# A gated-LoRA and Taylor-attention kernel: who makes the fp16 high copies of the gated values

### What is the reference?

```python
def mole(x, W, b, A, Bm, Rw):          # 3 experts (e) of rank 8 (r)
    gates = softmax(einsum('bsd,de->bse', x, Rw))
    base = einsum('bsd,dh->bsh', x, W) + b
    z = einsum('bsd,edr->ebsr', x, A)
    zg = z * transpose(gates, (2, 0, 1))[..., None]   # the gated values
    return base + (1 / 8) * einsum('ebsr,erh->bsh', zg, Bm)

def ffn(x):                             # 128 -> 512 -> 128
    return mole(relu(mole(x, W1, b1, A1, B1, R1)), W2, b2, A2, B2, R2)

# x: 32 sequences x 256 tokens x 128, fp32
x = x + 0.5 * ffn(layernorm(x))
x = x + taylor_attention(layernorm(x))  # 16 heads, second-order feature map, causal
x = x + 0.5 * ffn(layernorm(x))
```

### What was edited?

In rounds of two sequences, `gates` ends with `zg` and signals `gated`; ScalarE copies `zg` to both high blocks of the strip, and signals `zs_hi_act`; VectorE waits for that and subtracts the high part for the low block. In the two rounds of one sequence VectorE still makes both high blocks from `ze` and the reciprocals. In ScalarE's list the copy is put after the exponentials of the round, or some places behind them. Some waits move with it, and TensorE gets three warm-up matmuls in attention.

```diff
 
+    def zs_both(self, r):
+
+        return self.zs_sb[:, r, 0:len(self.rounds[r]), :, :, 0:ER].rearrange("p i t k c -> p (i t) k c")[:, :, 0:3:2, :]
+
...
-            e.tensor_tensor(zg, ze, rec.broadcast_to([P, n * ST, ER]), ALU.mult)
-            self.chain.after(e.tensor_tensor(zs[:, :, 0:3:2, :], ze.unsqueeze(2).broadcast_to([P, n * ST, 2, ER]),
-                                             rec.unsqueeze(3).broadcast_to([P, n * ST, 2, ER]), ALU.mult))
-            self.chain.wait(e)
+            e.tensor_tensor(zg, ze, rec.broadcast_to([P, n * ST, ER]), ALU.mult).then_inc(self.gated, 1)
+
+        def zs_hi(r):
+            n = len(self.rounds[r])
+            ze = self.ze[:, r, 0:n, :, :].rearrange("p i t c -> p (i t) c")
+            rec = self.sm[:, r, 0:n, :].rearrange("p i t -> p (i t)").unsqueeze(2).unsqueeze(3)
+            e.tensor_tensor(self.zs_both(r), ze.unsqueeze(2).broadcast_to([P, n * ST, 2, ER]),
+                            rec.broadcast_to([P, n * ST, 2, ER]), ALU.mult).then_inc(self.zs_hi, 1)
+
+        def zs_lo(r):
+            n = len(self.rounds[r])
+            zs = self.zs_sb[:, r, 0:n, :, :, 0:ER].rearrange("p i t k c -> p (i t) k c")
+            zg = self.zg[:, r, 0:n, :, :].rearrange("p i t c -> p (i t) c")
             e.tensor_tensor(zs[:, :, 1, :], zg, zs[:, :, 0, :], ALU.subtract).then_inc(self.zs, 1)
...
+        def zs_hi(r):
+            n = len(self.rounds[r])
+            zg = self.zg[:, r, 0:n, :, :].rearrange("p i t c -> p (i t) c")
+            e.activation(self.zs_both(r), zg.unsqueeze(2).broadcast_to([P, n * ST, 2, ER]), ACT.Copy).then_inc(self.zs_hi_act, 1)
...
             dve.wait_ge(ff1.exps, 1)
             f1.gates(0)
+            dve.wait_ge(ff1.zs_hi_act, 1)
+            f1.zs_lo(0)
             dve.wait_ge(x_in[3], 16)
...
             dve.wait_ge(ff1.exps, 2)
             f1.gates(1)
-            dve.wait_ge(ff1.xT_hi, 4)
+            dve.wait_ge(ff1.zs_hi_act, 2)
+            f1.zs_lo(1)
             f1.xT_lo(3)
...
             dve.wait_ge(ff1.exps, 3)
             f1.gates(2)
+            dve.wait_ge(ff1.zs_hi_act, 3)
+            f1.zs_lo(2)
             dve.wait_ge(ff1.done_pool, 1)
...
             dve.wait_ge(ff1.exps, 4)
             f1.gates(3)
-            dve.wait_ge(att.q_hi_act, 1)
+            dve.wait_ge(ff1.zs_hi_act, 4)
+            f1.zs_lo(3)
             a.q_rest(0, 0)
...
             dve.wait_ge(ff2.exps, 1)
             f2.gates(0)
+            dve.wait_ge(ff2.zs_hi_act, 1)
+            f2.zs_lo(0)
             dve.wait_ge(att.out_ps, 3)
...
             dve.wait_ge(ff2.exps, 2)
             f2.gates(1)
+            dve.wait_ge(ff2.gated, 2)
+            dve.wait_ge(ff2.zs_hi_act, 2)
+            f2.zs_lo(1)
             dve.wait_ge(ff2.z2_ps, 2)
             f2.logits(2)
             dve.wait_ge(ff2.exps, 3)
             f2.gates(2)
+            dve.wait_ge(ff2.gated, 3)
+            dve.wait_ge(ff2.zs_hi_act, 3)
+            f2.zs_lo(2)
             dve.wait_ge(ff2.zsT_ps, 4)
             f2.zsT(1, 3)
-            dve.wait_ge(ff2.h_hi, 5)
             f2.h_lo(2, 0)
             dve.wait_ge(ff2.h_hi, 6)
             f2.h_lo(2, 1)
...
             f2.gates(3)
+            f2.zs_hi(3)
+            dve.wait_ge(ff2.zs_hi, 1)
+            f2.zs_lo(3)
             dve.wait_ge(ff2.z2_ps, 4)
             f2.logits(4)
             dve.wait_ge(ff2.y_ps, 1)
             f2.residual(1)
             dve.wait_ge(ff2.exps, 5)
             f2.gates(4)
+            f2.zs_hi(4)
+            dve.wait_ge(ff2.gated, 5)
+            dve.wait_ge(ff2.zs_hi, 2)
+            f2.zs_lo(4)
             dve.wait_ge(ff2.y_ps, 2)
             f2.residual(0)
...
             act.wait_ge(ff1.logits, 1)
             f1.exps(0)
+            act.wait_ge(ff1.gated, 1)
+            f1.zs_hi(0)
             zero_values(0)
             act.wait_ge(second_there, 16)
             act.activation(m.w2h[:, :, :], second_in[:, :, 0:YW], ACT.Copy, scale=WS).then_inc(w2_hi, 1)
...
             f1.exps(1)
             act.wait_ge(ff1.xT_ps, 4)
             f1.xT_hi(3)
+            act.wait_ge(ff1.gated, 2)
+            f1.zs_hi(1)
             act.wait_ge(att_there, 16)
             act.activation(m.awh[:, :], aw_in[:, :], ACT.Copy, scale=WS).then_inc(aw_hi, 1)
...
             act.wait_ge(ff1.logits, 3)
             f1.exps(2)
+            act.wait_ge(ff1.gated, 3)
+            f1.zs_hi(2)
             act.wait_ge(ff1.y_ps, 1)
             f1.y_out(0)
             act.wait_ge(ff1.h_ps, 5)
@@ -1228,6 +1275,8 @@
...
             f1.exps(3)
             act.wait_ge(att.q_ps, 1)
             a.q_hi(0, 0)
+            act.wait_ge(ff1.gated, 4)
+            f1.zs_hi(3)
             act.wait_ge(att.k_ps, 1)
             a.k_hi(0)
...
             f2.exps(0)
             act.wait_ge(att.sums_ps, 16)
             a.sums(3, 0)
+            act.wait_ge(ff2.gated, 1)
+            f2.zs_hi(0)
             act.wait_ge(ff2.zsT_ps, 1)
             f2.zsT(1, 1)
...
             act.wait_ge(ff2.logits, 2)
             f2.exps(1)
+            act.wait_ge(ff2.gated, 2)
+            f2.zs_hi(1)
             act.wait_ge(ff2.logits, 3)
             f2.exps(2)
             act.wait_ge(ff2.zsT_ps, 3)
             f2.zsT(1, 2)
             act.wait_ge(ff2.h_ps, 5)
             f2.h_hi(2, 0)
+            act.wait_ge(ff2.gated, 3)
+            f2.zs_hi(2)
             act.wait_ge(ff2.h_ps, 6)
             f2.h_hi(2, 1)
             act.wait_ge(ff2.h_ps, 7)
@@ -1501,6 +1556,7 @@
...
             pe.wait_ge(att.squares, 1)
             a.q_hi(1)
             a.q_lo(1)
+            warm_up(3, 5)
             pe.wait_ge(att.xn, 2)
             a.xT(2)
             pe.wait_ge(att.squares, 3)
...
             pe.wait_ge(att.sums_act, 4)
             a.ytok(3)
+            pe.wait_ge(ff2.gated, 1)
             pe.wait_ge(ff2.zs, 1)
             f2.zsT(1, 1)
...
             pe.wait_ge(ff2.zs, 3)
             f2.zsT(1, 3)
-            pe.wait_ge(ff2.h_hi, 5)
             f2.second_hi(2, 0, True)
             pe.wait_ge(ff2.zsT_dve, 2)
```

More of the change, by code:

```diff
@@ L155, in __init__ @@
         self.exps = sem("exps")
+        self.gated = sem("gated")
+        self.zs_hi = sem("zs_hi")
+        self.zs_hi_act = sem("zs_hi_act")
         self.zs = sem("zs")
@@ L225, in gates @@
             zg = self.zg[:, r, 0:n, :, :].rearrange("p i t c -> p (i t) c")
-            zs = self.zs_sb[:, r, 0:n, :, :, 0:ER].rearrange("p i t k c -> p (i t) k c")
             self.chain.after(e.tensor_reduce(sm, self.ex[:, r, 0:n, :, :], AX.X, ALU.add))
@@ L255, in residual @@
                                    op0=ALU.mult, op1=ALU.add).then_inc(self.done, 1)
-        ops.xT_lo, ops.logits, ops.gates, ops.zsT, ops.h_lo, ops.residual = xT_lo, logits, gates, zsT, h_lo, residual
+        ops.xT_lo, ops.logits, ops.gates, ops.zs_hi, ops.zs_lo = xT_lo, logits, gates, zs_hi, zs_lo
+        ops.zsT, ops.h_lo, ops.residual = zsT, h_lo, residual
         return ops
@@ L279, in y_out @@
                          scale=0.5 / (WS * WS)).then_inc(self.y_read, 1)
-        ops.xT_hi, ops.exps, ops.zsT, ops.h_hi, ops.y_out = xT_hi, exps, zsT, h_hi, y_out
+        ops.xT_hi, ops.exps, ops.zs_hi, ops.zsT, ops.h_hi, ops.y_out = xT_hi, exps, zs_hi, zsT, h_hi, y_out
         return ops
```

### What did one profiled run look like?

The page is one execution under the profiler, slowest core; times in us unless marked ns, Lnnn a source line. Parts: engine busy times, 40 slices in busy tenths (PEclk is TensorE's granted clock), DMA queues, the critical chain, the costliest instruction groups (busy, mean ns, idle before and its releaser), DMA issues.

```text
span 88.6 us, 2653 instructions; the slowest of 8 cores (87.7 to 88.6 us)
## 1 busy us (share of the span) xinstructions
PE 78.2 (88%) x1053; PEld 56.5 (64%) x1053; DVE 71.0 (80%) x257; ACT 61.4 (69%) x120; POOL 39.1 (44%) x102
## 2 busy tenths in 40 slices
PE   4997869999998676989999999999999999999820
PEld 1336657898794433555585557566769899889510
DVE  4478797999999996996990869769778999879960
ACT  6385489668575979988989999896651864257410
POOL 4630218003333068899699676999800311000030
PEclk9999999999999999999999999999999999999996
DMA  1889200000000000000000000000000000000042
GB/s 52 157 212 279 99 4 7 0 0 0 0 11 0 0 0 0 4 0 7 0 7 0 0 0 7 0 0 11 0 0 7 0 0 0 0 7 0 0 138 98
DMA packets 1964, 2.46 MB, mean 28 GB/s; under 512 B 224, under 2 KB 1600, under 8 KB 1952
## 3 DMA queue, kind: packets, MB, share of 16 engines
q1 hardware_dynamic: 1952, 2.29, 9.5%
HBM read 1.77 MB, written 0.52 MB: 26 GB/s over the span
## 4 chain that ended last, share of the span: by engine, by line
PE 37%; DVE 28%; POOL 13%; ACT 8%; DMA 6%; SPq 3%; issue 2%
PE ps L533 18%; PE ps L299 16%; DMA x_sb<-inputs 6%; POOL G L522 6%; DVE hl L249 5%; POOL G_last L522 5%; ACT G L499 4%; DVE ql L441 2%; ACT G_last L499 2%; POOL ff_rs L119 2%; DVE ff_zg L238 2%; DVE ff_zs_sb L239 2%; DVE ff_zs_sb L242 2%; DVE ff_bn L84 2%; PE ps L322 1%
## 5 line engine op out<-in xcount | busy, mean ns | idle before, releaser
L499 ACT ACTIVATE G<-ps 128x1024 f32<-128x1024 f32 x16 | 16.0, 1036 | 1.6 <-PE ps L533 1.6
L119 POOL TENSOR_TENSOR ff_rs<-ff_ve,neg_half 128x2 f32<-128x2 f32 x8 | 6.1, 761 | 16.5 <-DVE ff_ve L92 16.4
L290 POOL TENSOR_TENSOR x_sb<-x_sb,y_sb 128x256 f32<-128x256 f32 x5 | 3.6, 725 | 21.1 <-ACT y_sb L278 21.1
L522 POOL TENSOR_SCALAR_AFFINE_SELECT G<-G 128x256 f32<-128x256 f32 x32 | 11.9, 406 | 2.1 <-ACT G L499 2.1
L522 POOL TENSOR_SCALAR_AFFINE_SELECT G_last<-G_last 128x256 f32<-128x256 f32 x32 | 11.9, 407 | 0.8 <-ACT G_last L499 0.8
L275 ACT ACTIVATE hh<-ps 128x512 f16<-128x512 f32 x16 | 9.3, 599 | 2.3 <-PE ps L299 2.0
L249 DVE SCALAR_TENSOR_TENSOR hl<-ps,hh 128x512 f16<-128x512 f32 x16 | 10.6, 683 | 0.2
L533 PE MATMUL ps<-G,vf 128*32 128x256 f32 x128 | 10.1, 385 | 0.5 <-POOL G L522 0.3
L299 PE MATMUL ps<-w2h,hh 128*128 128x155 f16 x64 | 10.1, 231 | 0.0
L299 PE MATMUL ps<-w2l,hh 128*128 128x155 f16 x64 | 10.1, 232 | 0.0
L499 ACT ACTIVATE G_last<-ps 128x1024 f32<-128x1024 f32 x8 | 7.8, 1036 | 1.0 <-PE ps L533 0.9
(11 more groups left out here) (135 smaller groups left out, 217.2 us busy)
## 6 DMA issues: line engine op xcount, KB each, us to landing
x_sb<-inputs SPq DMA_DIRECT2D x4, 128.0 KB, 4.4
out_x<-x_sb SPq DMA_DIRECT2D x4, 128.0 KB, 2.2
aw_in<-inputs SPq DMA_DIRECT2D x1, 384.0 KB, 5.6
second_in<-inputs SPq DMA_DIRECT2D x1, 320.0 KB, 5.8
stack_in<-inputs SPq DMA_DIRECT2D x1, 192.0 KB, 4.2
first_in<-inputs SPq DMA_DIRECT2D x1, 144.0 KB, 3.3
first_in<-inputs SPq DMA_DIRECT2D x1, 128.0 KB, 3.9
stack_in<-inputs SPq DMA_DIRECT2D x1, 48.0 KB, 5.2
```

What stands on the lines that cost most here:

```text
L119: e.tensor_tensor(self.rs[:, s, :], self.ve[:, s, :], self.m.neg_half[:, :], ALU.pow).then_inc(self.rstd, 1)
L290: e.tensor_tensor(xs, xs, self.y_sb[:, s, :], ALU.add).then_inc(self.done_pool, 1)
L499: e.activation(self.squared(b, part, pair), self.score_pair(b, part, pair), ACT.Square, bias=1.0, scale=0.25 / (WS * WS)).then_inc(self.sq ...
L522: last = e.affine_select(out=g[:, k:k + 2, :], in_=g[:, k:k + 2, :], compare_op=ALU.is_ge, fill=0.0, base=0, pattern=[[0, 2], [1, P]], cha ...
```

### How long did it take before?

| | |
|---|---|
| time, median of 3 runs | 90.09 us (89.71 to 90.66) |
| the profiled execution's own time | 90.35 us |
| its span, slowest core | 88.6 us (cores 87.7 to 88.6) |
| TensorE matmuls | 78.2 us busy, 88% |
| VectorE | 71.0 us, 80% |
| ScalarE | 61.4 us, 69% |
| GpSimd | 39.1 us, 44% |
| chain that ended last | PE 37%, DVE 28%, POOL 13%, ACT 8%, DMA 6% |

### Faster or slower?

Slower: a run takes 2.7% more time than it did.

The changed kernel takes 92.67 us (median of 4 runs, 92.65 to 92.75), the kernel before 90.2 us (median of 4, 89.71 to 90.66). The ratio is 1.0268, 95% interval 1.0244 to 1.0292: slower by 2.7%, or 2.4 to 2.5 us. The profiled span grew from 88.6 to 90.9 us.

What follows compares the result with a forecast made beforehand. The prediction took no engine alone as the bound, but short pieces handed between engines. Terms of 1.2 + 0.4 + 0.2 + 0.6 = 2.4 us, less 0.4 for slack in attention, gave 92.1 us, range 90.9 to 93.1.

Steps and rivals of the forecast that it cites:

- The largest term: First feed-forward, round 2: the copy ahead of y_sb and hidden activations makes the transposes 1.2 us later.
- the 0.2 us of the first two rounds: First feed-forward, rounds 0 and 1: each 0.1 us longer even with ScalarE free, 0.2 us in the sum.
- The hand-over on a free ScalarE: Two-sequence rounds: about 0.33 us of copy plus some 0.04 us each way makes a round 0.1 us longer.
- Round 3: First feed-forward, round 3: the copy stands behind qh, so the low part starts 0.4 us later.
- 0.4 us taken off for slack in attention: Attention: slack there was to take 0.4 us off the summed loss of 2.4 us.
- the second feed-forward, 0.6 us: Rounds 0 and 1 cost a little that TensorE has behind it; round 2's copy, behind a hidden tile, delays a transpose 0.6 us.
- The strongest way to the other side: Attention swallows 1.6 us, 0.6 us less VectorE work pays for second feed-forward waits: 90.2 us; no chance of its own.
- Three added matmuls in attention: Attention: the three added matmuls fall in idle time of TensorE, with no term in the sum.

Runs made afterwards that it cites:

- the two worst-placed copies moved: Changed kernel with round 2's copy behind sequence 2's hidden activations (first feed-forward) and ahead of its first hidden activation (second): 92.06 us, ratio 1.0184 to before.
- four on ScalarE: Changed kernel with copies of first feed-forward rounds 2 and 3 and second feed-forward round 2 back on VectorE: 91.15 us, ratio 1.0084 to before.

### Why was the prediction right, and which of its steps missed?

The main cause, outright: VectorE's next instruction, the low part, needs the high copy, so nothing is gained by giving the copy away; and ScalarE, which works through its list in order, either reaches the copy late or holds up other work for it. With all seven copies back on VectorE (and four waits back in place that the change had dropped), the kernel took 90.49 us beside 90.53 for the kernel before; with the seven on ScalarE it is 2.7% slower. VectorE saved 2.0 us of copying and waits 4.0 us for ScalarE's copies, but only a part of this waiting counts. Along the chain, the lag of 2.40 us of the changed kernel is made up of 0.10 us of a later load of x (chance of the trace), 0.25 in rounds 0 and 1 of the first feed-forward, 0.77 in its round 2, 0.44 in its round 3, nothing in attention, 0.79 in the second feed-forward up to 79 us, and 0.07 in the last rounds.

- **Slower, and most of all by round 2 of the first feed-forward: right. The total was close partly by luck.** 92.1 us was forecast, 2.0 us more than before, in a range of 90.9 to 93.1; 92.67 was measured, 2.5 more. Two entries that were too large (0.2 counted twice, about 0.25 in round 2) made up for most of two that were too small (0.4 of slack that was not there, 0.2 in the second feed-forward).
- **The largest term: round 2 of the first feed-forward, 1.2 us.** The copy was put ahead of y_sb and the hidden tile of sequence 2, which had been ready. The forecast had y_sb at 22.45 and the transposes near 23.9; the trace's chain has 22.42 and 23.95. This mechanism holds: with this one copy on ScalarE and the six others on VectorE, the stretch from the first statistics to the matmuls behind these transposes is 0.78 us longer, and with the copy moved behind the hidden tiles it is 0.57 us shorter than in the whole change. But the size is not: without the 0.2 us of the rounds ahead and the 0.1 of the load, the round cost 0.77 us, not 1.0. The forecast kept `zg` at the 0.55 us of the kernel before; it took 0.26, as told in the last section. As an estimate, the order alone would have cost 0.77 + 0.29 = 1.06 us.
- **A term was counted twice.** The 1.2 us already held the 0.2 us of the first two rounds (gated values at 22.15 instead of 21.95), and the sum added 0.2 again. Its terms make 2.2 us, not 2.4. The traces have 1.02 us for both, from the first statistics up to the 44 matmuls behind round 2's transposes, of which 0.25 belong to rounds 0 and 1.
- **The hand-over on a free ScalarE, 0.1 us, was right, with 0.13 in both first rounds.** The copy takes 0.36 us where 0.33 was estimated. The Trainium skill, page "ScalarE: Activation LUTs", section "What ACT_TABLE_LOAD costs", gives 186 ns plus 0.833 ns per element for an activation with immediate scale and bias, which as an estimate is 0.35 us for 192 elements; this copy is given no bias tensor, and the trace's 0.36 us agrees.
- **Round 3, behind ScalarE's 0.69 us of qh: 0.4 us forecast, 0.44 measured.** From the start of the gated values to the start of the low part it is 1.00 us (29.27 to 30.27) against 0.56 before. The forecast's own figures (0.33 us of copy behind the end of qh at 28.87) would give a little more, 0.5; the copy started at 29.88, 0.11 us before qh was over.
- **The step that failed: 0.4 us taken off for slack in attention.** There was none. The changed kernel lags 1.54 us behind at the first scores of attention (31.47 before), 1.55 at the statistics in its middle (54.03) and 1.54 at the transposes behind it (67.77). With round 2 of the first feed-forward as the only one delayed, the stretch from there to the last residual was as long as before within 0.06 us. The chain through attention moved as a whole.
- **A term that was mis-sized: the second feed-forward, 0.6 us.** The forecast held rounds 0 and 1 to be hidden behind TensorE's work. Round 0 was: its low part came 0.31 us later relative to the gated values, and before the change TensorE reached its transposes only 0.89 us after the strip was ready (66.71 to 67.60). Round 1 was not: TensorE's transposes had started 0.05 us after their strip was ready (low part 76.47 to 76.73, transposes at 76.78), so there was nothing to hide in, and it cost 0.19 us. Round 2, whose copy stood behind a hidden tile, cost 0.60, as forecast. The lag grew from 1.54 to 2.33.
- **The strongest way to the other side, that attention swallows the delay and less work for VectorE pays for the rest (90.2 us), fell on both halves.** The lag stayed, and VectorE's saved time came back as waiting. Besides, the copies that left VectorE in the second feed-forward stood ahead of 79 us, where the chain runs through TensorE.
- **Three added matmuls in attention cost nothing, as forecast:** they ran at 35.64, TensorE still sat idle for 0.32 us until 36.45, and with the copies back on VectorE and these matmuls kept the kernel was as fast as before.

What stays open: with the two worst-placed copies moved, the kernel is still 1.8% slower (1.2 to 2.5%). Its trace shows 1.37 us, of which about 0.4 us are round 3 of the first feed-forward, behind qh, for which no other place was tried; the rest are hand-overs of 0.13 to 0.20 us in five rounds and 0.08 us that is there with all copies on VectorE too. An order in which VectorE has other work between the gated values and the low part was not tried, nor was dropping the four waits without the copies.

### What carries over to other kernels?

Before moving an operation to a less busy engine, ask what the old engine does until the result is back. Here its very next instruction read the result, and the operation's time was replaced by the other engine's time plus two hand-overs (0.56 us became 0.69 at best, 1.16 at worst). Look in the receiving engine's list at what stands behind the new place and was ready already: the engine takes its list in order and holds all of it back, here for 1.3 us a tile that did not depend on the copy. And where a kernel is a chain of short pieces through several engines, count a delay at full size until a trace shows a gap that takes it up: attention had none in 36 us, while 0.31 us in round 0 of the second feed-forward vanished in a gap of 0.89 us.

### What did the runs show of the hardware that was not expected?

The same VectorE operation, `zg` in round 2, took 0.55 us before and 0.26 us after. What differs is GpSimd. Its residual, a sum of two SBUF tensors, in the kernel before:

```profile
21.11 0.73 POOL L290 TENSOR_TENSOR x_sb<-x_sb,y_sb 128x256 f32<-128x256 f32 x1 [5.93 <-ACT y_sb L278]
```

VectorE's operation ran from 21.41 to 21.96, beside it. After, the residual ran from 22.77 and met no VectorE operation; VectorE sat idle from 22.71 to 23.53. With round 2's copy moved behind the hidden tiles, y_sb was early again, GpSimd's residual ran from 21.83 to 22.55, and VectorE's operation was long again:

```profile
22.13 0.54 DVE L244 TENSOR_TENSOR ff_zg<-ff_ze,ff_sm 128x96 f32<-128x96 f32 x1
```

It is so in all seven kernels: in the five where the residual ran beside `zg` of this round (before, all copies on VectorE, four on ScalarE, one and two moved) it took 0.54 or 0.55 us, and in the two where it did not (the whole change, one copy on ScalarE) 0.26. ScalarE's work beside it is not the reason: in round 1 of the kernel before, `zg` (18.19 to 18.45) ran beside a ScalarE copy of 0.83 us (from 17.97) and took 0.26. So the late residual gave back some 0.29 us in the changed kernel, and its round 2 looks cheaper than its order alone would make it. The Trainium skill, page "GPSIMD Engine Reference", section "Specifications", says that GpSimd shares its SBUF interface with VectorE and contends with VectorE instructions that have two SBUF inputs; `zg` has two, and the traces agree.

A wait of its own costs a little too. In the last round, where VectorE waits for two signals ahead of the low part in place of one, the low part starts 0.09 us after the copy ends (86.67 to 86.76) against 0.03 before (84.33 to 84.36). In the round before it, where it still waits for one signal, it starts 0.02 us after the copy ends (85.11 to 85.13). With all copies on VectorE the second wait of the last round is still there, and the stretch from the matmuls behind round 2's transposes to the last residual is 0.08 us longer than before; most of that is this wait.
